# Layer 2 of a feature-interaction tower: a tile of 32 heads in ten PSUM banks in place of eight

## What was changed

A tile of layer 2 becomes ten banks, by turns for ScalarE (A) and VectorE (D). The first two hold four heads (512 columns), the other eight three (384 columns of a bank of 512). Each engine still takes 16 heads a tile, but which heads those are changes: heads 0 to 3, 8 to 10, 14 to 16, 20 to 22 and 26 to 28 go to ScalarE. The numbers of TensorE instructions, of waits and of semaphore counts follow; the rings keep their four and three banks.

```diff
 HEADS = BANK // MAPS
-BANKS = FIELDS // HEADS
-EVEN = "ADADADAD"
...
+ORDER = "ADADADADAD"
+SIZES = (4, 4, 3, 3, 3, 3, 3, 3, 3, 3)
+FIRST = [sum(SIZES[:k]) for k in range(len(SIZES) + 1)]
+BANKS = len(ORDER)
+A_SIZES, D_SIZES = ([size for size, who in zip(SIZES, ORDER) if who == this] for this in "AD")
+A_EACH, D_EACH = len(A_SIZES), len(D_SIZES)
+A_HEADS, D_HEADS = sum(A_SIZES), sum(D_SIZES)
+A_UPTO, D_UPTO = ([each * tile for tile in range(CHUNKS * TILES + 1)] for each in (A_EACH, D_EACH))
+
+def d_heads_upto(n):
+    return n // D_EACH * D_HEADS + sum(D_SIZES[:n % D_EACH])
...
@@ weigh_tile (ScalarE)
                     act.wait_ge(act_bank, n + 1)
-                    for j in range(HEADS):
-                        h = HEADS * k + j
-                        last = nc.scalar.activation(prod[i][:, HEADS * a + j, :],
+                    for j in range(SIZES[k]):
+                        h = FIRST[k] + j
+                        slot += 1
+                        last = nc.scalar.activation(prod[i][:, slot - 1, :],
                                                     t_act[n % ARING][:, j * MAPS:(j + 1) * MAPS], ACT.Copy,
                                                     scale=weigh[p][:, i, h:h + 1])
@@ add_tile (VectorE)
                     dve.wait_ge(dve_bank, n + 1)
-                    for j in range(HEADS):
-                        h, step = HEADS * k + j, HEADS * d + j
+                    for j in range(SIZES[k]):
+                        h, step = FIRST[k] + j, step + 1
@@ layer2 (TensorE)
-                        wait(pe, added, (n - DRING + 1) * HEADS)
+                        if n >= DRING:
+                            pe.wait_ge(added, d_heads_upto(n - DRING + 1))
...
-                    w = slice(k * BANK, (k + 1) * BANK)
-                    nc.tensor.matmul(bank[:, :], cur_hi[p][:, cols], w_hi[:, w], start=True, stop=False)
-                    nc.tensor.matmul(bank[:, :], cur_hi[p][:, cols], w_lo[:, w], start=False, stop=False)
-                    nc.tensor.matmul(bank[:, :], cur_lo[p][:, cols], w_hi[:, w], start=False, stop=True).then_inc(done, 1)
+                    w, to = slice(FIRST[k] * MAPS, FIRST[k + 1] * MAPS), bank[:, 0:SIZES[k] * MAPS]
+                    nc.tensor.matmul(to, cur_hi[p][:, cols], w_hi[:, w], start=True, stop=False)
+                    nc.tensor.matmul(to, cur_hi[p][:, cols], w_lo[:, w], start=False, stop=False)
+                    nc.tensor.matmul(to, cur_lo[p][:, cols], w_hi[:, w], start=False, stop=True).then_inc(done, 1)
```

More of the change, by code:

```diff
@@ L31 @@
 T1, T2 = TOP1 // 128, TOP2 // 128
-W_PIECES = BANKS
+W_PIECES = FIELDS // HEADS
 W_EARLY = 4
@@ L36 @@
          10: [(slice(0, 5), slice(5, 10)), (slice(0, 2), slice(2, 4)), (slice(0, 1), slice(4, 5))]}
-HALVES = [banks * HEADS // 2 for banks in A_BANKS]
+HALVES = [A_HEADS // 2] * (CHUNKS * TILES)
 FOLDED = [sum(len(FOLDS[half]) for half in HALVES[:tile]) for tile in range(CHUNKS * TILES + 1)]
@@ L285, in halve @@
                 pool.wait_ge(weighed, A_UPTO[tile + 1])
-                pool.wait_ge(added, D_UPTO[tile + 1] * HEADS)
+                pool.wait_ge(added, (tile + 1) * D_HEADS)
                 nc.gpsimd.dma_start(prod[i][:, dst, :].rearrange("x h n -> x (h n)"),
@@ L417, in weigh_tile @@
                     act.wait_ge(weigh_ready, c + 1)
-                for a, k in enumerate([k for k in range(BANKS) if ORDER[tile][k] == "A"]):
+                slot = 0
+                for a, k in enumerate([k for k in range(BANKS) if ORDER[k] == "A"]):
                     n = A_UPTO[tile] + a
                     act.wait_ge(act_bank, n + 1)
-                    for j in range(HEADS):
-                        h = HEADS * k + j
-                        last = nc.scalar.activation(prod[i][:, HEADS * a + j, :],
+                    for j in range(SIZES[k]):
+                        h = FIRST[k] + j
+                        slot += 1
+                        last = nc.scalar.activation(prod[i][:, slot - 1, :],
                                                     t_act[n % ARING][:, j * MAPS:(j + 1) * MAPS], ACT.Copy,
@@ L510, in transpose @@
                 wait(dve, weighed, A_UPTO[max(c - 1, 0) * TILES])
-                wait(dve, added, D_UPTO[max(c - 1, 0) * TILES] * HEADS)
+                wait(dve, added, max(c - 1, 0) * TILES * D_HEADS)
                 nc.vector.transpose(weigh[p][:, :, :].rearrange("p i h -> p (i h)"), emb[p][:, :]).then_inc(weigh_ready, 1)
@@ L568, in add_tile @@
                     dve.wait_ge(weigh_ready, c + 1)
-                for d, k in enumerate([k for k in range(BANKS) if ORDER[tile][k] == "D"]):
+                step = -1
+                for d, k in enumerate([k for k in range(BANKS) if ORDER[k] == "D"]):
                     n = D_UPTO[tile] + d
@@ L585, in add_tile @@
                         else:
-                            dve.wait_ge(added, D_UPTO[tile] * HEADS + step - 1)
+                            dve.wait_ge(added, tile * D_HEADS + step - 1)
                             nc.vector.scalar_tensor_tensor(dst, src, w, dst, ALU.mult, ALU.add).then_inc(added, 1)
@@ L594, in last_fold @@
                 dve.wait_ge(weighed, A_UPTO[-1])
-                dve.wait_ge(added, D_UPTO[-1] * HEADS)
+                dve.wait_ge(added, CHUNKS * TILES * D_HEADS)
                 for step, wide in enumerate((8, 4, 2)):
@@ L804, in layer2 @@
                     if c == 0 and i == 0:
-                        pe.wait_ge(wl_ready, k + 1)
-                    if ORDER[tile][k] == "D":
-                        n = D_UPTO[tile] + ORDER[tile][:k].count("D")
+                        pe.wait_ge(wl_ready, -(-FIRST[k + 1] // HEADS))
+                    if ORDER[k] == "D":
+                        n = D_UPTO[tile] + ORDER[:k].count("D")
                         bank, done = t_dve[n % DRING], dve_bank
-                        wait(pe, added, (n - DRING + 1) * HEADS)
+                        if n >= DRING:
+                            pe.wait_ge(added, d_heads_upto(n - DRING + 1))
                     else:
-                        n = A_UPTO[tile] + ORDER[tile][:k].count("A")
+                        n = A_UPTO[tile] + ORDER[:k].count("A")
                         bank, done = t_act[n % ARING], act_bank
                         wait(pe, weighed, n - ARING + 1)
-                    w = slice(k * BANK, (k + 1) * BANK)
-                    nc.tensor.matmul(bank[:, :], cur_hi[p][:, cols], w_hi[:, w], start=True, stop=False)
-                    nc.tensor.matmul(bank[:, :], cur_hi[p][:, cols], w_lo[:, w], start=False, stop=False)
-                    nc.tensor.matmul(bank[:, :], cur_lo[p][:, cols], w_hi[:, w], start=False, stop=True).then_inc(done, 1)
+                    w, to = slice(FIRST[k] * MAPS, FIRST[k + 1] * MAPS), bank[:, 0:SIZES[k] * MAPS]
+                    nc.tensor.matmul(to, cur_hi[p][:, cols], w_hi[:, w], start=True, stop=False)
+                    nc.tensor.matmul(to, cur_hi[p][:, cols], w_lo[:, w], start=False, stop=False)
+                    nc.tensor.matmul(to, cur_lo[p][:, cols], w_hi[:, w], start=False, stop=True).then_inc(done, 1)
             def turn_sums(chunks):
@@ L872, in _ @@
             for f in range(T1):
-                pe.wait_ge(added, (D_UPTO[-1] - DRING + f + 1) * HEADS)
+                pe.wait_ge(added, d_heads_upto(D_UPTO[-1] - DRING + f + 1))
                 rows = slice(f * 128, (f + 1) * 128)
```

## What the kernel has to compute

```python
x0 = prev = e                                       # [512, 32, 32], gathered from 32 tables
for W in filters:                                   # [1024, 128], then [32 * 128, 128]
    z = jnp.einsum('bhd,bmd->bhmd', x0, prev)
    z = z.reshape(b, h * m, d)
    cur = jax.nn.relu(jnp.einsum('bpd,pn->bnd', z, W[0]))
    prev = cur
    outs.append(cur)
z = jnp.sum(jnp.concatenate(outs, axis=1), axis=-1)  # [512, 256]
h = jnp.concatenate([z, dense_ctx], axis=1)
h = jnp.maximum(h @ W_top1 + b_top1, 0.0)
h = jnp.maximum(h @ W_top2 + b_top2, 0.0)
y = h @ W_top3
```

## Where the time went without the edit

| | before |
|---|---|
| median of 3 runs | 850.3 us |
| profiled execution, its own time | 850.33 us |
| its span in the profile | 848.5 us |
| mean granted TensorE clock | 0.996 |
| TensorE matmul (PE) busy | 841.9 us, 99%, 3556 instructions |
| weight loads (PEld) busy | 669.3 us, 79%, 3556 |
| VectorE (DVE) busy | 796.3 us, 94%, 2423 |
| ScalarE (ACT) busy | 693.5 us, 82%, 2260 |
| GpSimd (POOL) busy | 665.0 us, 78%, 677 |
| chain that ended last | PE 95%, DVE 2%, DMA 2%, ACT 1% |

### One profiled run, no edit

How to read it: one execution, slowest core, us unless ns; L and a number is a source line. 1 busy time by engine, 2 the same in 40 slices (tenths; PEclk the granted TensorE clock), 3 DMA queues, 4 the chain that set the end, 5 groups by cost and what they waited for, 6 DMA issues and landing times.

```text
span 848.5 us, 13975 instructions
## 1 busy us (share of the span) xinstructions
PE 841.9 (99%) x3556; PEld 669.3 (79%) x3556; DVE 796.3 (94%) x2423; ACT 693.5 (82%) x2260; POOL 665.0 (78%) x677
## 2 busy tenths in 40 slices
PE   8999999999999999999999999999999999999998
PEld 3778888888888888888888888888888888888874
DVE  5889999999999999999999999999999999999992
ACT  3678888888888888888888888888888888889862
POOL 6467888788888878888888888888878888877680
PEclk9999999999999999999999999999999999999998
DMA  5888667787666778667767876677867667784530
GB/s 172 219 203 185 140 132 164 159 189 169 155 166 137 159 165 189 161 149 163 144 159 173 184 168 140 150 152 162 183 165 153 163 145 160 164 187 77 99 75 1
DMA packets 55094, 131.05 MB, mean 154 GB/s; under 512 B 8036, under 2 KB 19140, under 8 KB 55013
## 3 DMA queue, kind: packets, MB, share of 16 engines
q0 software_dynamic: 22384, 68.70, 43.6%
q1 hardware_dynamic: 31090, 58.79, 23.5%
q10 hardware_dynamic: 1539, 2.67, 1.0%
HBM read 59.35 MB, written 4.20 MB: 75 GB/s over the span
## 4 chain that ended last, share of the span: by engine, by line
PE 95%; DVE 2%; DMA 2%; ACT 1%; POOL 0%; issue 0%; ACTq 0%; DVEq 0%
PE t_act L817 13%; PE t_act L818 13%; PE t_act L819 13%; PE t_dve L819 13%; PE t_dve L817 13%; PE t_dve L818 13%; PE acc L777 3%; PE acc L786 2%; PE acc L785 2%; PE acc L787 2%; DMA prod<-prod 1%; PE acc L793 1%; DMA v_last<-w0c_dram 1%; PE acc L762 1%; DVE prod L599 0%; PE t_act L895 0%
## 5 line engine op out<-in xcount | busy, mean ns | idle before, releaser
L424 ACT ACTIVATE prod<-t_act,weigh 128x128 f32<-128x128 f32 x2048 | 574.4, 380 | 82.2 <-PE t_act L819 76.3
L588 DVE SCALAR_TENSOR_TENSOR prod<-t_dve,weigh,prod 128x128 f32<-128x128 f32 x1792 | 475.1, 344 | 1.7 <-DVE prod L588 0.8
L303 POOL TENSOR_TENSOR prod<-prod 128x512 f32<-128x512 f32 x254 | 300.6, 1183 | 43.5 <-DMA prod<-prod 33.3
L817 PE MATMUL t_act<-w_hi,cur_hi 128*128 128x512 f32 x512 | 200.6, 392 | 0.0
L818 PE MATMUL t_act<-w_lo,cur_hi 128*128 128x512 f32 x512 | 199.8, 390 | 0.0
L819 PE MATMUL t_act<-w_hi,cur_lo 128*128 128x512 f32 x512 | 199.8, 390 | 0.0
L818 PE MATMUL t_dve<-w_lo,cur_hi 128*128 128x512 f32 x512 | 199.6, 390 | 0.0
L819 PE MATMUL t_dve<-w_hi,cur_lo 128*128 128x512 f32 x512 | 199.6, 390 | 0.0
L817 PE MATMUL t_dve<-w_hi,cur_hi 128*128 128x512 f32 x512 | 199.5, 390 | 0.0
L287 POOL DMA_DIRECT2D prod<-prod x127 | 119.8, 943 | 68.2 <-DVE prod L588 46.0
L268 POOL DMA_INDIRECT emb<-table_dram,all_ids x128 | 138.0, 1078 | 38.1 <-issue 30.1
(11 more groups left out here) (94 smaller groups left out, 646.1 us busy)
## 6 DMA issues: line engine op xcount, KB each, us to landing
prod<-prod POOLq DMA_DIRECT2D x127, 512.0 KB, 5.3
x_shift<-x_rows SPq DMA_DIRECT2D x62, 512.0 KB, 6.5
x_pair<-x_rows SPq DMA_DIRECT2D x94, 128.0 KB, 4.9
x_same<-x_rows SPq DMA_DIRECT2D x31, 256.0 KB, 3.2
x_rows<-emb SPq DMA_DIRECT2D x64, 64.0 KB
w_raw<-w_dram ACTq DMA_DIRECT2D x8, 256.0 KB, 4.2
emb<-table_dram,all_ids POOLq DMA_INDIRECT x128, 2.8
w_raw<-wt_dram SPq DMA_DIRECT2D x2, 512.0 KB, 7.1
```

The lines of the kernel that those rows point to most:

```text
L303: nc.gpsimd.tensor_tensor(src[:, dst, :], src[:, dst, :], src[:, other, :], ALU.add).then_inc(folded, 1)
L424: last = nc.scalar.activation(prod[i][:, HEADS * a + j, :], t_act[n % ARING][:, j * MAPS:(j + 1) * MAPS], ACT.Copy, scale=weigh[p][:, i, h ...
L588: nc.vector.scalar_tensor_tensor(dst, src, w, dst, ALU.mult, ALU.add).then_inc(added, 1)
L817: nc.tensor.matmul(bank[:, :], cur_hi[p][:, cols], w_hi[:, w], start=True, stop=False)
```

## On the chip

The edit cost 3.5% of the run time.

The change makes the kernel slower: 880.8 us (median of 4 runs, 879.38 to 882.06) against 851.0 us (median of 4 runs, 849.89 to 853.94), a ratio of 1.0346 with a 95% interval of 1.0319 to 1.0372. The forecast was 861.0 us in a range of 850.3 to 875.0.

What follows compares the result with a forecast made beforehand. TensorE was taken to bound the kernel in layer 2. Six added matmuls at 14 ns, 84 ns a tile over 128 tiles, gave 10.7 us with nothing for stalls: 861.0 us predicted, range 850.3 to 875.0.

Steps and rivals of the forecast that it cites:

- Which engine bounds the kernel: In layer 2, TensorE was claimed to bound at 5.45 us a tile without waits, VectorE following closely at 4.2 us.
- A fixed cost of each matmul: In layer 2 on TensorE, 14 ns a matmul beside its columns; six added a tile, 84 ns, times 128 tiles, 10.7 us.
- The rival of no cost: In TensorE's layer 2 matmuls, the 14 ns go with the columns: time ends at 850.5 us; chance within 0.2% 0.18.
- The rival of a floor by the weight load: At TensorE's 384-column matmuls, the 0.19 us load sets a floor, adding 43 us or above; no separate chance given.
- both consumers are quicker a head than TensorE, so I add nothing for stalls: At VectorE's and ScalarE's shallower bank rings in layer 2, nothing added for TensorE stalls, but room left above.

## Review

### Why the prediction was right in its direction and wrong in its size

**The main cause of the outcome.** The change costs 29.7 us (880.8 against 851.0 us), in two parts of about equal size. One is a wait that the prediction put at zero: TensorE waits 0.46 us in each chunk for VectorE to free a PSUM bank, about 14 us over 31 chunks. With one 0.69 us step of VectorE moved behind that bank, and all else as in the change, this wait was gone and the time fell from 880.8 to 868.1 us, by 12.7 us; the same move in the kernel of before gave a ratio of 1.0002 (0.9973 to 1.0031). The other part is the time of 768 more matmuls. Eight banks with 30 matmuls a tile over the same columns took 12.6 us more than eight banks with 24 (864.4 against 851.7 us), 16 ns for each added one. In ten banks the steps of TensorE come to more, 19 ns for each, 14 us. In the traces the two parts add up: a chunk is 24.96 us before the change, 25.42 us with ten banks and no wait, and 25.89 us with ten banks and the wait.

**Which engine bounds the kernel: right.** Layer 2 sets the pace through TensorE, which had no gaps in it before (0.227 us for each matmul of 512 columns); the added matmuls and the added wait both showed in the time.

**A fixed cost of each matmul: right in kind, low in size.** The prediction took 14 ns a matmul from 227 ns for 512 columns against 213 ns at 2.4 GHz, forecast 174 ns for 384 columns, and summed 10.7 us. The step of 384 columns measured 174 ns and that of 256 columns 119 ns, which leaves 12 ns beside 54 ns for each 128 columns. So the kind of cost and the 174 ns were right, and the sum was still too low. The added matmuls by themselves cost 12.6 us in eight banks, 16 ns each, and 14 us by the steps in ten banks, 19 ns each. The term left out that the 512-column steps become longer in a tile that has shorter ones too: their mean was 227.1 ns before, 229.0 in the eight banks with split matmuls and 230.5 in the ten. What lengthens them was not tried, nor were the two more bank handovers a tile taken by themselves; they can be part of the 19 ns. The Trainium skill, "TensorE: Matmul & The Clock Gate", section "Wait — 56ns, not 53.3ns?", says that successive matmuls start N / 1.2 GHz apart at the lower clock, and N / 2.4 GHz plus about 2.5 ns at the higher. The first half agrees with this trace (427 ns for 512 columns); in the second the measured 227 ns is above its 215.7 ns, and the measurement decides.

**The rival of no cost: refuted.** If the 14 ns went with the columns, eight banks with 30 matmuls over the same columns would have stayed at 851 us; they took 864.4.

**The rival of a floor by the weight load: rightly set aside.** Each load is recorded as 188 ns, but two in the top layers had been seen to start 0.11 us apart. With 256 columns a step took 119 ns, well below 188. The Trainium skill, same page, section "LDWEIGHTS (loading the stationary operand)", gives a load of P columns as P / 1.2 ns, by which 128 columns are an estimated 107 ns. The 0.11 us agree.

**The step that failed: "both consumers are quicker a head than TensorE, so I add nothing for stalls".** The stall that it put at nothing measured 0.46 us a chunk, 14 us in all. The rate of VectorE was right (0.26 us a head, 4.2 us a tile, against 5.45 us of TensorE), and its busy share even fell from 94% to 90%. ScalarE was not the trouble: with VectorE's step moved, the 384-column steps averaged 0.174 us with no wait for ScalarE's ring among them. But this ring was held up by a stretch in which VectorE does something else, which its mean rate does not show. Ahead of tile 0 VectorE spends 2 us on layer 1's inputs and a transpose, and frees its first bank of the tile near 417.7 us in the changed kernel's trace. With four VectorE banks a tile and a ring of four, the bank is wanted again only in tile 1, after TensorE's 1.6 us of layer 1; in the trace of before that is 2.2 us after it is free. With five a tile it is wanted within tile 0, right ahead of that layer 1 work, at 417.4 us. Such a wait needs no added matmul: the kernel of before with a ring of three VectorE banks and its matmuls unchanged took 881.8 us, 29.9 us more, and TensorE waited 0.60 us a chunk at the same place for the fourth VectorE bank of tile 0 (and 0.30 us in tile 3).

**The range.** Its upper end of 875 us left 14 us above the forecast, for the ring among other things. The wait alone, 14 us, takes all of that, and the matmul term, low by some 4 us, goes beyond it.

### What to carry to other kernels

When a unit of work is cut into more pieces over a ring of the same number of buffers, write down when each buffer is wanted again and when the consumer, with its longest other job in front of it, gives it back; here mean rates and busy shares did not show this. Cutting matmuls that run back to back costs TensorE time for each added piece, here 16 to 19 ns, though the columns stay the same. The 12 ns read from single steps is less than that, so price such a cut from a whole tile. A recorded idle time in front of a matmul is too low; take waits from the distance between starts. Price a small move by where it lands: moving all of VectorE's 2 us behind the bank, in place of the one short step, ran into GpSimd's folds and took 893.1 us, 12.3 more than the change alone.

### What the runs showed of the hardware

A two-input operation of VectorE on SBUF and a two-input operation of GpSimd on SBUF held each other up in these traces. With layer 1's products (128x1024 fp32) moved to just after the start of GpSimd's two folds they took 2.47 us in place of 1.22, the 128x512 subtraction behind them 1.21 in place of 0.69, and the two folds 3.31 us. The same subtraction, started just ahead of the folds by the trace, kept its 0.69 us and the folds took 2.58; beside VectorE's multiply-adds from PSUM alone two such folds took 2.11 us in the kernel before. Those multiply-adds kept their pace (14 in 3.70 to 3.71 us). In the kernel of before with eight banks, moving 2 us of VectorE's work by one bank cost 37.7 us this way.

At the granted 2.4 GHz a stream of fp32r matmuls with a new weight load each steps by 119, 174 and 227 ns for 256, 384 and 512 columns, which is 54 ns for each 128 columns and 12 ns over, while at the granted 1.2 GHz nothing is over (427 ns for 512 columns). Where those 12 ns come from was not tried.
